# One value quad moved ahead of the next unit's scores, and loads that wait for half of a node

## What was changed

In `attn_unit` the quads come one group behind the scores instead of two, and the tail keeps one quad instead of two, so that the next unit's first scores stand between a unit's last two quads. In the causal layer this now also holds for blocks with two groups. Apart from this, the loads of an edge's source wait, for each half, for the two writes that hold it, and not for all four.

```diff
-            if ngrp <= 2 and prev_tail is not None:
+            if ngrp == 1 and prev_tail is not None:
                 prev_tail()
             emit_scores(0)
-            if ngrp > 2 and prev_tail is not None:
+            if ngrp > 1 and prev_tail is not None:
                 prev_tail()
             if ngrp > 1:
                 emit_scores(1)
             if prev_finish is not None:
                 prev_finish()
-            for g in range(2, ngrp):
-                emit_pv_quad(g - 2)
-                emit_scores(g)
+            if ngrp > 1:
+                emit_pv_quad(0)
+                for g in range(2, ngrp):
+                    emit_scores(g)
+                    emit_pv_quad(g - 1)
+            else:
+                pass
 
             def tail():
-                if ngrp >= 2:
-                    emit_pv_quad(ngrp - 2)
                 emit_pv_quad(ngrp - 1)
...
+            x1b_marks.append(dSb.n)
...
-        node_write_dma = {-1: (dSb, dSb.n)}
+        node_write_dma = {-1: (dSb, [x1b_marks[1], x1b_marks[3]])}
...
-                src_ready[0].wait(SE, src_ready[1])
+                src_ready[0].wait(SE, src_ready[1][tb])
...
-                    node_write_dma[ink][0].wait(SE, node_write_dma[ink][1])
+                    node_write_dma[ink][0].wait(SE, node_write_dma[ink][1][tb])
...
+                    nsc_marks.append(dSn.n)
...
-            node_write_dma[c] = (dSn, dSn.n)
+            if not is_last:
+                node_write_dma[c] = (dSn, [nsc_marks[1], nsc_marks[3]])
```

More of the change, by code:

```diff
@@ L783, in build_nc @@
         ln_cst = [0]
+        x1b_marks = []
         for qb in range(NQB):
@@ L980, in build_nc @@
             is_last = (c == 5)
+            nsc_marks = []
             attn_pe_end = [0]
```

## The program it belongs to

```python
# layer 0, B = 8, T = 2048: causal, 8 heads, keys and values shared by 4 heads each
scores = jnp.where(causal, q @ k.T * scale, finfo.min)
x = _layernorm(x + (softmax(scores) @ v) @ wo)

# six nodes
nodes = {-1: x}
for c in range(6):
    nsrc = min(c + 1, 5); snode = c - nsrc
    eq, ek, ev = (lind + nsrc - 1, lind, lind + nsrc // 2)
    in_q, in_k, in_v = (c - 1, snode, snode + nsrc // 2)
    q = ew[c, 0] * (nodes[in_q] @ We[eq] + be[eq])
    k = ew[c, 1] * (nodes[in_k] @ We[ek] + be[ek])
    v = ew[c, 2] * (nodes[in_v] @ We[ev] + be[ev])
    nodes[c] = act_w[c] * _mha(q, k, v, Wq[c], Wk[c], Wv[c], Wo[c]) + q
    lind += nsrc
out = _layernorm(x + _layernorm(nodes[5], ln_g, ln_b))
```

## Baseline

| what | value |
| --- | --- |
| time, two runs | 8344.46 us and 8703.56 us |
| the profiled execution's own time | 8317.07 us |
| its span, slowest core (core 3) | 8316.0 us |
| spans of the eight cores | 8276.7 to 8316.0 us |
| granted TensorE clock, share of full speed | 0.827 to 0.831 |
| TensorE matmuls busy | 5967.3 us (72%) |
| ScalarE busy | 2453.5 us (30%) |
| VectorE busy | 1746.0 us (21%) |

### One profiled run, no edit

One profiled execution on the slowest core, in us unless ns is written; L12 is line 12 of the kernel. 1 busy time (PEld: TensorE's weight loads), 2 busy tenths in 40 slices (PEclk: granted clock), 3 DMA queues, 4 the chain that ended last, 5 costly groups with the idle time before them and its releaser, 6 DMA issues.

```text
span 8316.0 us, 67834 instructions; the slowest of 8 cores (8276.7 to 8316.0 us)
## 1 busy us (share of the span) xinstructions
PE 5967.3 (72%) x22250; PEld 2168.8 (26%) x22250; DVE 1746.0 (21%) x2473; ACT 2453.5 (30%) x2040; POOL 59.1 (1%) x71
## 2 busy tenths in 40 slices
PE   6455577777786777977778967779777789656655
PEld 3111132222332222422223412224222234211211
DVE  3332122111122102131112131111301112332133
ACT  0122312444123342114441224331144421223322
POOL 0000000000000000000000000000000000000000
PEclk8677787888897888978889978889788899767767
DMA  3000031000330011410003300023200024000000
GB/s 76 26 26 11 25 81 32 11 11 11 66 61 6 11 21 36 101 26 11 11 11 76 71 16 10 11 46 71 52 14 11 11 46 102 5 26 11 16 26 21
DMA packets 179542, 271.77 MB, mean 33 GB/s; under 512 B 5696, under 2 KB 116608, under 8 KB 179222
## 3 DMA queue, kind: packets, MB, share of 16 engines
q0 software_dynamic: 69680, 111.42, 8.3%
q10 hardware_dynamic: 96128, 113.25, 4.4%
q1 hardware_dynamic: 13414, 42.76, 1.6%
HBM read 286.55 MB, written 67.11 MB: 43 GB/s over the span
## 4 chain that ended last, share of the span: by engine, by line
PE 62%; ACT 16%; DVE 10%; issue 7%; DMA 4%; DVEq 1%; ACTq 0%; SPq 0%; POOLq 0%
PE psS L57 26%; PE psA L57 24%; ACT Dm L57 12%; PE psY L57 7%; PE psM L57 6%; ACT rowb L57 4%; DVE LNw L57 3%; DVE Dm L57 2%; DVE rowb L57 2%; DVE psS L57 1%; DMA x1w<-x 1%; DVE mask_sb L57 1%; DVE x1w L57 1%; DMA A<-nsc 1%; DMA nsc<-x1w 0%
## 5 line engine op out<-in xcount | busy, mean ns | idle before, releaser
L57 ACT ACTIVATE Dm<-psS,negC 128x2048 bf16<-128x2048 f32 x848 | 1668.4, 1967 | 2230.5 <-PE psS L57 2024.5
L57 PE MATMUL psS<-A,B 128*128 128x512 bf16 x3392 | 1027.1, 431 | 686.2 <-ACT Dm L57 664.4
L57 DVE CAST mask_sb<-rowb 1x512 bf16<-1x512 f32 x192 | 79.8, 415 | 3473.6 <-ACT rowb L57 3473.6
L57 PE MATMUL psY<-Dm,Cv 128*128 128x512 bf16 x1696 | 597.0, 489 | 284.4 <-DVE Dm L57 236.9
L57 PE MATMUL psA<-Dm,Cv 128*128 128x512 bf16 x1696 | 575.1, 474 | 283.0 <-DVE Dm L57 236.9
L57 PE MATMUL psA<-Dm,Wb 128*128 128x512 bf16 (+1 forms) x2624 | 673.4, 415 | 87.9 <-DVE Dm L57 83.0
L57 PE MATMUL psM<-Dm,on_b 128*1 128x512 bf16 x1808 | 570.0, 437 | 158.0 <-ACT Dm L57 155.9
L57 PEld LDWEIGHTS psS<-A,B 128*128 128x128 bf16 x3392 | 318.6, 103 | 1348.1 <-issue 1204.2
L57 PE MATMUL psS<-Dm,Wb 128*128 128x512 bf16 (+1 forms) x2624 | 593.8, 379 | 0.0
L57 PE MATMUL psA<-Dm,on_b 128*1 128x512 bf16 (+1 forms) x1712 | 508.1, 424 | 8.3 <-DVE Dm L57 8.3
L57 PE MATMUL psA<-A,Wb 128*128 128x512 bf16 x1280 | 310.7, 399 | 119.5 <-DMA A<-nsc 56.8
(11 more groups left out here) (115 smaller groups left out, 3703.5 us busy)
## 6 DMA issues: line engine op xcount, KB each, us to landing
A<-nsc ACTq DMA_DIRECT2D x36, 1024.0 KB, 13.4
Wb<-ffn_We POOLq DMA_DIRECT2D x15, 2048.0 KB, 16.4
qsp<-Dm SPq DMA_DIRECT2D x6, 4096.0 KB, 27.1
Dm<-qsp ACTq DMA_DIRECT2D x24, 1024.0 KB, 6.7
nsc<-x1w POOLq DMA_DIRECT2D x20, 1024.0 KB, 11.3
x1w<-x ACTq DMA_DIRECT2D x32, 512.0 KB, 3.3
B<-x1b ACTq DMA_DIRECT2D x16, 1024.0 KB, 23.6
Wb<-ffn_Wv POOLq DMA_DIRECT2D x6, 2048.0 KB, 20.5
```

The source lines that it names most:

```text
L57: r = f(*a, **k)
```

## Expected

At handovers neither TensorE nor ScalarE is full; scores and exponential alternate through one set of psS banks. From the profiled 8317 us, 189 x 1.7 = 320 us and 20 us for loads give about 7980, between 7680 and 8150.

## On the chip

Faster: a run takes 8.0% less time than it did.

The kernel after takes 7807.32 us (median of 12 runs, 7656.07 to 8002.77), the kernel before 8376.29 us (median of 10 runs, 8306.36 to 8703.56). The ratio is 0.9205, interval [0.9185, 0.9226]: 8% faster.

What follows compares the result with a forecast made beforehand.

Steps and rivals of the forecast that it cites:

- the 340 that I had summed: Whole kernel: 320 us from 189 handovers at 1.7 us each, plus 20 us from loads waiting by halves.
- The mechanism of the idle time: Handover between units: one value quad moves into TensorE's 2.27 us idle time, filling all but about 0.45 us.
- the price of a handover: Handover between units, in a unit read as 18.93 us long: 1.7 us saved each, 189 times, 320 us.
- a further 280 us: Wait of about 2.6 us behind the handover: if full clock survives, another 1.6 us per handover; one chance in three.
- the 7700 us of that case: Whole kernel's time if TensorE's full clock survives the wait of about 2.6 us; one chance in three.
- The loads that wait for half of a node: First loads of nodes 0 and 1, freed by half-wise waits: 20 us taken of 101.6 us idle time.
- The opposite case: 0.45 us waits ahead of each score group keep the clock at half: unit about 23 us, about 9000 us; slower 0.03.

## Review

### Why the prediction was right in direction and too small

I had forecast 7980 us from the 8317 us of the profiled execution, between 7680 and 8150. The median of 7807 us lies in that range, but the ratio of 0.9205 makes 7656 us of 8317, just under it: a gain of 661 us, nearly twice the 340 that I had summed. That the median still falls in the range owes nothing to the sum.

The main cause: moving one value quad into TensorE's wait at the handover between two units took 3.5 us off a typical unit of one head (20.60 to 17.09 us), and this had two parts of like size. The idle time went, 2.27 to 0.45 us per handover; and the matmuls behind it, most of which used to run at half speed because of that wait, now run at full speed. With the old order kept and only the wait filled with eight matmuls whose results nobody reads, a unit took 18.91 us with the granted clock at 0.91 instead of 0.83, and the kernel 3.4% less time than before (interval 2.3 to 4.6%): that is the clock's part alone. With the new order and the old loads the kernel took 7697 to 7748 us, 7.9% less than before: both parts.

- The mechanism of the idle time was right. I had said that the wait ahead of the next unit's scores would shrink from 2.27 to about 0.45 us: 0.45 measured. I had said that the row chain (activations, cast, copy, product) would then release the next quad after a wait of about 2.6 us: 2.58. A unit of 18.93 us was to become 17.2 us: 17.09.
- The step that failed is the length of a unit before, and with it the price of a handover. I read it from a single handover, 18.93 us long, behind whose 2.27 us wait four scores happened to take 1.02 us, and I took that as the rule. In 153 of the 197 such waits of the trace the scores behind them ran wholly or partly at half speed (up to 1.87 us per four), and a typical unit took 20.6 us. So the 1.7 us that I counted per handover, 320 us for 189 of them, was the idle part alone, and that part came as summed: the idle time ahead of scores and quads fell by 289 + 36 = 325 us. What the sum put at nothing is the speed of the matmuls behind this wait: the same 22250 matmuls took 279 us less. The kernel with only the waits filled shows about as much by itself (288 us less on the core that I read), and the new order alone took about 610 us less than the kernel before (8310 to 7700 us).
- On the clock I named the wrong wait. I had hung a further 280 us, and the low end of the range, on whether the full clock survives the wait ahead of a unit's first quad as it falls from 2.83 to 2.6 us. Mostly it does not: in the unit shown that quad still takes 1.86 us per four, and of 120 such units of the trace 11 ran at full clock from end to end. The time came out near the 7700 us of that case for another reason, which is luck. With ten unread matmuls in this wait as well, the quad took 1.02 us, a unit 15.70 us, and the granted clock was 1.00 throughout the unit, so the price that I gave for it (1.6 us) was about right (1.39). The 280 us are too few by my own count: 189 handovers at 1.6 us make 302.
- The loads that wait for half of a node were sized too small: I took 20 us, and the idle time behind the loads of A fell by 52 us (119.5 to 67.3). The place was right: in the first loads of nodes 0 and 1 it fell from 44.8 and 28.3 us to 17.4 and 4.1. With the loads changed alone the ratio was 0.9965 [0.9917, 1.0014], which does not tell it from none, but core by core the kernel ended some 45 us earlier (8253 to 8262 us against 8295 to 8313); it is not the main cause.
- The opposite case, half speed throughout because every score group has a short wait ahead of it, did not come: a unit with three waits of 0.45 us has a granted clock of 0.90, against 0.83 before, and of 515 groups of four behind such waits in the trace of after none ran at half speed.

The two speeds are two levels of TensorE's clock: a group of four of 512 columns takes 1.86 us at the half level (1.2 GHz) and 1.02 at the full one (2.4 GHz), 0.84 / 4 = 0.21 us per matmul. The Trainium skill (TensorE: Matmul & The Clock Gate, "Wait — 56ns, not 53.3ns?") gives 426.7 ns from start to start at the half level and 215.7 ns at the full one, for 512 columns; the difference is 211 ns, and the trace agrees. The same page of the Trainium skill ("A second HAM failure mode: psum-queue depth-cycling") describes a kernel whose matmul groups cycle through PSUM banks with short idle times between them, so that its clock swings between the two levels. By that rule the order that leaves less idle time gains clock as well, which is what the unit's granted clock shows (0.83, then 0.90, and 1.00 with both waits filled).

### What to carry to other kernels

A wait of TensorE can have two prices, its own length and the slower matmuls behind it (here the waits of 2.27 and 2.57 us had both, those of 0.45 us only the first); look at the duration of the group that follows a wait, over many repetitions and not in one, before you count only the idle time. If nothing useful can be moved into such a wait, a few matmuls with unread results can recover the clock's part, as they did here in both places. They are free only where they end before the wait would have: ten of them ahead of a quad that did not wait delayed it by 2.2 us. Where a periodic stage is to be sized, take the period from a long stretch: one handover read here was 1.7 us shorter than most.

### What was not expected of the hardware

Equal waits do not give equal clocks. Of the 197 score groups behind waits of about 2.3 us before, 34 ran at full speed and 10 more at up to 1.4 us per four. Behind the wait for the row chain (2.83 us) every quad of before ran wholly or partly at half speed; with only the handover's wait filled, 60 of 133 quads behind this same wait ran at full speed. And behind the 2.57 us wait of after 41 of 133 quads ran at full speed, and in 29 of these units the fall came some matmuls later, as in this unit of after (timeline of TensorE, core 3):

```profile
3680.45 1.02 PE L57 MATMUL psY<-Dm,Cv 128*128 128x512 bf16 x4 [2.57 <-DVE Dm L57]
3681.40 1.49 PE L57 MATMUL psM<-Dm,on_b 128*1 128x512 bf16 x4
3682.82 1.89 PE L57 MATMUL psS<-A,B 128*128 128x512 bf16 x4
3684.50 1.40 PE L57 MATMUL psY<-Dm,Cv 128*128 128x512 bf16 x4
3685.83 1.02 PE L57 MATMUL psM<-Dm,on_b 128*1 128x512 bf16 x4
```

The price is similar in the two units of after shown: (1.49 - 1.02) + (1.89 - 1.04) + (1.40 - 1.03) = 1.69 us lost here, and 0.84 + 0.55 = 1.39 in the one above. And unread matmuls, which only add work, made a kernel on eight cores faster by 3.4%.
